# Attention products on one core: three matmuls of 128 columns in place of two of 256

### What is the reference?

```python
q = xn @ w_q.T      # (8, 128, 32 * 128), xn: rms-normed x
k = ctx @ w_k.T     # ctx: (8, 128, 512)
v = ctx @ w_v.T
# per batch element and head, everything float32:
s = q_h @ k_h.T + position_bias[h] + mask      # 128 x 128
p = softmax(s)
o_h = p @ v_h                                  # 128 x 128
x = x + tanh(g_xattn[1]) * (concat(o_h) @ w_out.T)
```

### What does the change do?

The scores go to PSUM bank 3 and values times probabilities to bank 4, four results of 128 columns side by side in each. Each result is accumulated by three matmuls of 128 columns. VectorE's reduction (after values times probabilities) and its addition of the second half of the scores to mask and bias are gone. ScalarE and VectorE read the product of values and probabilities from PSUM. TensorE's waits name the last readers of each bank.

```diff
--- before.py
+++ after.py
@@ -144,7 +144,8 @@
         pT_hi, pT_lo = pp[:, :, 0:P], pp[:, :, P:2 * P]
 
 
-        sc = psum[:, 3:5, :].rearrange("p k (a w) -> p (k a) w", a=2)
+        sc = PS[3].rearrange("p (b k) -> p b k", b=HB)
+        av = PS[4].rearrange("p (b q) -> p b q", b=HB)
 
 
 
@@ -242,10 +243,9 @@
         w_ready = [sem(f"w_ready{i}") for i in range(4)]
         qk_done, qk_hi_s, qk_lo_s = sem("qk_done"), sem("qk_hi"), sem("qk_lo")
         sc_done, bm_ready, bm_free = sem("sc_done"), sem("bm_ready"), sem("bm_free")
-        bm_summed = sem("bm_summed")
         max_s, nmx_s, exp_s, rs_s, p_s = (sem(n) for n in ("max_s", "nmx_s", "exp_s", "rs_s", "p_s"))
         pt_done, pt_hi_s, pt_lo_s = sem("pt_done"), sem("pt_hi"), sem("pt_lo")
-        pv_done, pv_summed = sem("pv_done"), sem("pv_summed")
+        pv_done, unit_seen = sem("pv_done"), sem("unit_seen")
         at_hi_s, at_lo_s = sem("at_hi"), sem("at_lo")
         fill_done, v_hi_s, fill_free = sem("fill_done"), sem("v_hi"), sem("fill_free")
         ld_words, ld_scales, deq_s, f13_hi, f13_ready, f2_hi, f2_ready = (
@@ -487,8 +487,8 @@
 
             def attended(i, u):
                 h, t = unit((u - 1) % 4)
-                act.wait_ge(pv_summed, i * 4 + u)
-                copy(at_hi[:, h, HALF * t:HALF * t + HALF].rearrange("p (a b) -> p a b", a=HB), E
+                act.wait_ge(pv_done, i * 4 + u)
+                copy(at_hi[:, h, HALF * t:HALF * t + HALF].rearrange("p (a b) -> p a b", a=HB), av
                      ).then_inc(at_hi_s, 1)
 
             def pair(i, first=False, last=False):
@@ -830,9 +830,8 @@
                 h, t = unit((u - 1) % 4)
                 at = slice(HALF * t, HALF * t + HALF)
                 dve.wait_ge(pv_done, i * 4 + u)
-                dve.tensor_reduce(E, sc.rearrange("p b (s q) -> p b q s", s=2), AX.X, ALU.add).then_inc(pv_summed, 1)
                 dve.wait_ge(at_hi_s, i * 4 + u)
-                sub(at_lo[:, h, at].rearrange("p (a b) -> p a b", a=HB), E,
+                sub(at_lo[:, h, at].rearrange("p (a b) -> p a b", a=HB), av,
                     at_hi[:, h, at].rearrange("p (a b) -> p a b", a=HB)).then_inc(at_lo_s, 1)
 
 
@@ -856,11 +855,10 @@
                 def maxima(u):
                     dve.wait_ge(sc_done, i * 4 + (u + 1))
                     dve.wait_ge(bm_ready, i * 4 + (u + 1))
-                    dve.tensor_tensor(bm[u % 2], sc[:, :, P:2 * P], bm[u % 2], ALU.add).then_inc(bm_summed, 1)
+                    dve.sem_inc(unit_seen, 1)
                     dve.wait_ge(mask_ready, 1)
-                    dve.wait_ge(bm_summed, i * 4 + (u + 1))
                     for b in range(HB):
-                        dve.tensor_tensor_reduce(S2[:, b, :], sc[:, b, 0:P], bm[u % 2][:, b, :],
+                        dve.tensor_tensor_reduce(S2[:, b, :], sc[:, b, :], bm[u % 2][:, b, :],
                                                  1.0, LOWEST, ALU.add, ALU.max, u_max[:, b:b + 1]
                                                  ).then_inc(max_s, 1)
                     dve.wait_ge(max_s, i * 16 + (4 * u + 4))
@@ -1112,12 +1110,15 @@
                 h, t = unit((u - 1) % 4)
                 v = slice(h * DH, (h + 1) * DH)
                 pe.wait_ge(pt_lo_s, i * 4 + u)
+                if u > 1 or not first:
+                    pe.wait_ge(at_lo_s, i * 4 + u - 1)
                 if h == 0:
                     pe.wait_ge(fill_free, 3 + fills(i, V_FILLS[2 * t][1], first))
                 for b in range(HB):
                     n = HB * t + b
-                    pe.matmul(sc[:, b, :], v_hi[:, n, v], pp[:, b, :], start=True, stop=False)
-                    last = pe.matmul(sc[:, b, :], v_lo[:, n, v], pp[:, b, :], start=False, stop=True)
+                    pe.matmul(av[:, b, :], v_hi[:, n, v], pT_hi[:, b, :], start=True, stop=False)
+                    pe.matmul(av[:, b, :], v_hi[:, n, v], pT_lo[:, b, :], start=False, stop=False)
+                    last = pe.matmul(av[:, b, :], v_lo[:, n, v], pT_hi[:, b, :], start=False, stop=True)
                 last.then_inc(pv_done, 1)
 
             def output_tile(i, k, h, first=False):
@@ -1158,11 +1159,12 @@
                 def scores(u):
                     pe.wait_ge(qk_lo_s, i * 8 + (2 * u + 2))
                     if u > 0 or not first:
-                        pe.wait_ge(pv_summed, i * 4 + u)
+                        pe.wait_ge(max_s, i * 16 + 4 * u)
                     for b in range(HB):
                         t = slice(b * P, (b + 1) * P)
-                        pe.matmul(sc[:, b, :], q_hi[:, t], kk[:, b, :], start=True, stop=False)
-                        last = pe.matmul(sc[:, b, :], q_lo[:, t], kk[:, b, :], start=False, stop=True)
+                        pe.matmul(sc[:, b, :], q_hi[:, t], k_hi[:, b, :], start=True, stop=False)
+                        pe.matmul(sc[:, b, :], q_hi[:, t], k_lo[:, b, :], start=False, stop=False)
+                        last = pe.matmul(sc[:, b, :], q_lo[:, t], k_hi[:, b, :], start=False, stop=True)
                     last.then_inc(sc_done, 1)
 
                 def input_tile(b):
```

### What did one profiled run look like?

One profiled execution on the slowest core, in us unless ns is written; L12 is line 12 of the kernel. 1 busy time (PEld: TensorE's weight loads), 2 busy tenths in 40 slices (PEclk: granted clock), 3 DMA queues, 4 the chain that ended last, 5 costly groups with the idle time before them and its releaser, 6 DMA issues.

```text
span 1189.9 us, 18716 instructions
## 1 busy us (share of the span) xinstructions
PE 1153.3 (97%) x6534; PEld 1003.4 (84%) x6534; DVE 796.8 (67%) x1878; ACT 461.0 (39%) x1091; POOL 301.3 (25%) x173
## 2 busy tenths in 40 slices
PE   7799899999999999999999999999999997999998
PEld 6678688888888888888888888888888885888886
DVE  7878766666666666666666666666666677777775
ACT  6513443434333443444433443434343334222221
POOL 2302232313222323313132323313132221221221
PEclk9999999999999999999999999999999999999999
DMA  7301011201010101201010101111010001322211
GB/s 281 91 2 36 18 34 52 66 22 53 22 53 22 53 22 53 71 26 53 22 53 22 53 22 53 55 42 53 22 53 22 27 27 53 107 106 106 90 69 71
DMA packets 20036, 64.19 MB, mean 54 GB/s; under 512 B 3104, under 2 KB 5152, under 8 KB 19888
## 3 DMA queue, kind: packets, MB, share of 16 engines
q1 hardware_dynamic: 20016, 63.94, 16.4%
HBM read 61.83 MB, written 2.10 MB: 54 GB/s over the span
## 4 chain that ended last, share of the span: by engine, by line
PE 89%; DVE 8%; issue 1%; ACT 1%; DMA 1%; POOL 0%; SPq 0%; DVEq 0%; POOLq 0%
PE psum L998 25%; PE psum L999 25%; PE psum L1000 25%; PE psum L1164 3%; PE psum L1165 2%; PE psum L1119 2%; PE psum L1120 2%; PE psum L1108 2%; DVE xT_lo L588 1%; DVE R L588 1%; DVE stat L599 1%; DMA X<-in_x 1%; DVE X L767 1%; PE psum L1012 0%; DVE X L669 0%
## 5 line engine op out<-in xcount | busy, mean ns | idle before, releaser
L588 DVE TENSOR_TENSOR R<-psum,R 128x512 fp32r<-128x512 f32 (+1 forms) x265 | 176.0, 686 | 173.6 <-ACT R L411 173.6
L411 ACT ACTIVATE R<-psum 128x512 fp32r<-128x512 f32 (+1 forms) x265 | 150.6, 597 | 276.3 <-PE psum L1000 261.8
L357 POOL TENSOR_TENSOR R<-RAW,R 128x1024 fp32r<-128x1024 f32 x64 | 154.5, 2414 | 396.6 <-ACT R L411 396.6
L411 ACT ACTIVATE R<-RAW 128x1024 fp32r<-128x1024 f32 (+2 forms) x189 | 147.1, 793 | 226.2 <-DVE RAW L833 127.1
L998 PE MATMUL psum<-xT_hi,R 128*128 128x512 f32 x432 | 169.7, 393 | 5.0 <-DVE xT_lo L588 5.0
L999 PE MATMUL psum<-xT_lo,R 128*128 128x512 f32 x432 | 169.1, 392 | 0.0
L1000 PE MATMUL psum<-xT_hi,R 128*128 128x512 f32 x432 | 168.7, 391 | 0.0
L998 PE MATMUL psum<-R 128*128 128x512 f32 x384 | 152.0, 396 | 4.9 <-DVE R L588 3.0
L999 PE MATMUL psum<-R 128*128 128x512 f32 x384 | 150.9, 393 | 0.0
L1000 PE MATMUL psum<-R 128*128 128x512 f32 x384 | 150.0, 391 | 0.0
L532 ACT ACTIVATE RAW<-RAW,u_nmx 128x128 f32<-128x128 f32 x256 | 99.9, 391 | 127.8 <-DVE u_nmx L867 127.8
(11 more groups left out here) (120 smaller groups left out, 2109.5 us busy)
## 6 DMA issues: line engine op xcount, KB each, us to landing
RAW<-in_weights SPq DMA_DIRECT2D x64, 512.0 KB, 4.1
RAW<-in_words SPq DMA_DIRECT2D x11, 773.0 KB, 4.4
RAW<-in_scales SPq DMA_DIRECT2D x11, 768.0 KB, 5.7
RAW<-in_ctxT SPq DMA_DIRECT2D x1, 2048.0 KB, 12.0
RAW<-in_ctx SPq DMA_DIRECT2D x1, 2048.0 KB, 17.7
RAW<-in_ab SPq DMA_DIRECT2D x1, 2048.0 KB, 7.7
RAW<-in_bias SPq DMA_DIRECT2D x16, 128.0 KB, 3.8
out_x<-X SPq DMA_DIRECT2D x8, 256.0 KB, 2.1
```

The source lines that it names most:

```text
L357: pool.tensor_tensor(w_lo[k], RAW1[:, k * BLK:(k + 1) * BLK], w_hi[k].bitcast(F32), ALU.subtract).then_inc(w_ready[k], 1)
L411: return act.activation(o, i, ACT.Copy, **k)
L588: return dve.tensor_tensor(o, a, b.bitcast(F32), ALU.subtract)
```

### How fast was the old version?

| quantity | value |
|---|---|
| time, median of 3 | 1194.13 us |
| time, lowest to highest | 1193.19 to 1195.17 us |
| span of the profiled execution | 1189.9 us |
| mean granted TensorE clock | 0.995 |
| TensorE matmuls, busy | 1153.3 us (97%), 6534 of them |
| TensorE weight loads, busy | 1003.4 us (84%) |
| VectorE, busy | 796.8 us (67%) |
| ScalarE, busy | 461.0 us (39%) |
| GpSimd, busy | 301.3 us (25%) |
| DMA queue 1, share of 16 engines | 16.4% |

### What was expected?

TensorE's matmul slots in the sixteen pairs of heads were taken to bound the kernel. 1194.1 + 61.4 for the third matmuls - 1.2 for the last sum gave 1254 us, range 1236 to 1425, with 0.90 for slower.

### Faster or slower?

Change in run time: +3.5%.

The changed kernel takes 1235.34 us (median of 4 runs, 1233.46 to 1235.39), against 1194.24 us before. The ratio is 1.0349, with a 95% interval of 1.0335 to 1.0362: slower by about 41 us. The forecast was 1254 us, with a range from 1236 to 1425 us.

A forecast was written before the change was run, and what follows sets the result against it.

The forecast's parts named there:

- TensorE as the limit: Inside the sixteen pairs of heads: TensorE, busy 97% of the span, sets the time by its slots' number and length.
- the new waits: TensorE's added waits on the last readers of the PSUM banks: they name work finished long before.
- The size of the slot: Scores and values times probabilities: a matmul slot stays 0.12 us, three instead of two, 512 groups, adding 61.4 us.
- What VectorE's sums were worth: 122 us of VectorE work TensorE was not waiting for; only at the last unit may 1.2 us come off.
- The way to a faster kernel: Scores and values: 128-column matmuls stream freely in 0.067 us, three in 0.20 us, ending near 1173 us; chance faster 0.08.
- The upper end of the range: Scores and values: a narrow matmul costs 0.23 us like 512 columns, 0.44 us more per group, about 1420 us.

### Why was the prediction right in its direction and wrong in its size?

The change replaced, in scores and in values times probabilities, two matmuls of 256 columns per batch element by three of 128 columns, and took two sums off VectorE. The kernel went from 1194.24 to 1235.34 us.

**The main cause: weight loads.** Each matmul brings its own load of 128 weight columns of 4 bytes, and in a row of such matmuls the loads start 0.11 us apart. With 256 moving columns each load starts together with the matmul before it and lies under it, and the slot is 0.12 us. The timeline of the kernel before shows it:

```profile
608.94 0.28 PE L1120 MATMUL psum<-R 128*128 128x256 f32 x1
608.94 0.19 PEld L1119 LDWEIGHTS psum<-R 128*128 128x128 f32 x1
609.06 0.28 PE L1119 MATMUL psum<-R 128*128 128x256 f32 x1
609.06 0.19 PEld L1120 LDWEIGHTS psum<-R 128*128 128x128 f32 x1
```

With 128 the loads still start 0.11 us apart, each 0.05 to 0.06 us after the matmul before it. The slot stays at 0.11 us, and there are three slots instead of two. With the weights cut to 64 columns and no other edit, the slot fell to 0.06 us and the time from 1235.34 to 1161.16 us. With the moving side cut to 64 columns the time stayed at 1234.56 us. With the three products written apart, without accumulation, it stayed at 1235.92 us. That the 64 weight columns also meant 64 output partitions in place of 128 was not tried by itself; that the loads start 0.11 us apart whether 128 columns stream (634.56, 634.67, 634.78 us) or 64 (633.89, 634.00, 634.11 us) speaks for the load. With 64 weight columns the loads start 0.06 us apart, a little over half of the 0.11 us for 128.

**The direction, TensorE as the limit: right.** The forecast said that TensorE's slots count, that VectorE's 122 us of sums were not waited for except at the last unit, and that the new waits name work finished long before. VectorE's busy time fell by 106.6 us (796.8 to 690.2) while the kernel got slower. In the changed kernel's trace no wait on the readers of the two PSUM banks shows. In 59 units of the inner pairs the kernel before takes 794.78 us, and the same kernel without VectorE's two sums takes 794.78 us too. The changed kernel takes 841.42 us.

**The size of the slot: this step failed.** The forecast had the transposes of 128 columns at 0.11 us each in the chain of the kernel before (four in 0.44 us), named the weight load as the likely reason, and then took 0.12 us, the slot of 256 columns. This made 0.12 us more per group (the three matmuls of one batch element in place of two) and 61.4 us in all, for 512 groups. In the trace a group costs 0.099 us more (46.64 us over the 472 groups of 59 units), which makes a slot 0.113 us and would be 50.6 us over 512. The timed runs agree nearly: the changed kernel and the one before without its sums both lack VectorE's sums and differ by 1235.34 - 1186.61 = 48.7 us. So 61.4 - 48.7 = 12.7 us of the 19 us by which the forecast missed are this term; some 11 us of them are the rounding up of a slot by 0.007 us, 1,536 times. Had the row been taken as it stood, three times 0.11 less 0.24 is 0.09 us per group, or 46 us.

**What VectorE's sums were worth: this step failed too, by less.** The forecast gave 1.2 us, for one wait behind the last unit, and put the first pair and the clock at nothing. The kernel before without the sums is 7.7 us faster (1186.61 against 1194.3 us, ratio 0.9939, interval 0.9922 to 0.9957). Three waits of TensorE in and behind the last pair shrank by 0.53, 0.99 and 1.55 us. Behind the middle one, in the profiled execution, TensorE's granted clock was at 0.51 for 3.4 us before, and it stayed at full level without the sums, worth 4.17 - 2.82 = 1.35 us. 1.4 us came from the first pair, where the granted clock was at 0.50 for 3.3 us before and at full level without the sums. Together that is, within 0.1 us, the 5.8 us between the spans of the two traces; where the other 1.9 us lies no kept trace shows. The program's order suggests why only the ends gain: in the inner pairs other matmuls lie between a product and its consumer, and at the ends there are few. That reading was not tried by itself.

The kernel without the sums so parts the measured 41.1 us (1235.34 - 1194.24) into 48.7 us for the matmuls (with the new banks and waits, which no run took by themselves) and -7.7 us for the sums; that these add up follows from how they are formed. A check from elsewhere is the 50.6 us from the trace: less 7.7 us it gives 42.9 us.

**The rivals: wrong.** The way to a faster kernel was that 128 columns stream freely in 0.067 us. Streaming is indeed that short, since with 64 weight columns the slot was 0.06 us, but with the load of 128 the matmuls came 0.11 us apart. The upper end of the range, a narrow matmul as dear as one of 512 columns (0.23 us), did not occur. The forecast gave it 0.44 us per group and 1420 us; three times 0.23 less 0.24 is 0.45 us, and about 1424 us. To hold it open, the range went up to 1425 us, while its lower end left only 18 us below the forecast. The measured time fell out at the bottom. The lower end should have followed from the 0.11 us of the transposes and some microseconds of waits at the ends.

### What carries over to other kernels?

Before splitting or narrowing matmuls, compare each one's moving columns with its weight columns and read the distance between starts, not the recorded durations. Here, with 128 weight columns of 4 bytes, 64 and 128 moving columns took 0.11 us and 256 took 0.12 us: going from 256 to 128 took 0.01 us off a matmul, and going from 128 to 64 took nothing off. Putting the high and low part side by side behind one weight load gave 256 columns in 0.12 us where one part gave 128 in 0.11 us, and the additions it left to VectorE cost little here: 7.7 us, against 48.7 us for the third matmul. What such an addition costs is to be read at both ends of the pipeline, with the granted clock beside it, and not only at the last wait.

### What did the runs show of the hardware?

- A row of matmuls with a weight load each (128 x 128, 4 bytes) took 0.11 us a matmul at a granted clock of 1.00, whether 128 or 64 columns streamed (changed kernel, and the run with 64 moving columns). With 64 weight columns and 128 moving columns it took 0.06 us, also at 1.00.
- At a lower granted clock the same matmuls took longer. In the first pair of the changed kernel the granted clock is 0.50, and the scores' matmuls start 0.21 to 0.22 us apart, against 0.11 us at 1.00. First the stretch, then the timeline of TensorE:

```profile
138.40:141.00 2.60, 2.60 (x15) 2.60 (x13) 1.69 (x3) 0.69 (x2) 0.00 (x0) 0.50 0.00 0
```

```profile
138.65 0.41 PE L1166 MATMUL psum<-R 128*128 128x128 f32 x1
138.86 0.41 PE L1167 MATMUL psum<-R 128*128 128x128 f32 x1
139.08 0.41 PE L1165 MATMUL psum<-R 128*128 128x128 f32 x1
```

- Three matmuls in a row that accumulate into the same 128 columns cost no more than three without accumulation into columns that rotate (1.29 us for twelve in both).
- Two waits of TensorE on VectorE went along with a stretch at the lower clock in the kernel before: behind the wait of 1.86 us in the last pair the granted clock was at 0.51 for 3.4 us, and behind one of 1.31 us in the first pair at 0.50 for 3.3 us. In the kernel without the sums the wait was 0.87 us in the one place and gone in the other, and the clock stayed at 1.00. That the shorter waits kept it up is not shown: behind a wait of 2.96 us further on in the kernel before the granted clock was 1.00.
